# A graph-attention and mixture-of-experts layer: VectorE's weight split moved between two score steps

### What does this kernel compute?

```
q = x @ wq.T + bq ; k = x @ wk.T + bk ; v = x @ wv.T + bv        # x: 384 x 1024
q2 = (q @ wiq.T + biq).reshape(N, H, D).transpose(1, 0, 2)        # H = 16, D = 64
k2 = ... wik, bik ; v2 = ... wiv, biv
scores = einsum('hnd,hmd->hnm', q2, k2) * scale + mask[None]
attn = softmax(scores, axis=-1)
out = einsum('hnm,hmd->hnd', attn, v2)
x = x + out.reshape(N, 1024) @ wo.T + bo
x = x + experts(layernorm(x))        # top 2 of 4, hidden 704
```

### Which lines change?

In the third unit (`m == 2`) of phases with attention VectorE takes `w_ahead`, the low half of the next weight block, after the first of its two score steps instead of ahead of both and of `output_part`. ScalarE and TensorE keep their order.

```diff
             def inner_phase(r, it, i, att_on, tail):
                 for m in range(3):
                     k6 = 3 * i + m
-                    w_ahead(it, k6)
+                    if not (m == 2 and att_on):
+                        w_ahead(it, k6)
                     if m == 2 and tail:
                         output_part(r, 1 - i)
                     if att_on:
                         att_step(r, 1 - i, 2 * m, True, tail, not tail)
+                        if m == 2:
+                            w_ahead(it, k6)
                         att_step(r, 1 - i, 2 * m + 1, True, tail, not tail)
```

### What does the profiler show before the change?

One profiled execution on the slowest core, in us unless ns is written; L12 is line 12 of the kernel. 1 busy time (PEld: TensorE's weight loads), 2 busy tenths in 40 slices (PEclk: granted clock), 3 DMA queues, 4 the chain that ended last, 5 costly groups with the idle time before them and its releaser, 6 DMA issues.

```text
span 512.6 us, 12448 instructions
## 1 busy us (share of the span) xinstructions
PE 486.4 (95%) x4696; PEld 374.6 (73%) x4696; DVE 364.9 (71%) x812; ACT 279.9 (55%) x491; POOL 117.8 (23%) x147
## 2 busy tenths in 40 slices
PE   6998999999999999999988999989999999999986
PEld 6865666666777777677778998648888868887852
DVE  6599885444677777777768287988766776766777
ACT  3654444445677677777777014244555554555641
POOL 6037677720111101001060000500010010000650
PEclk9999999999999999999999999989999999999998
DMA  7779999999998878778869934297898599877923
GB/s 286 264 176 226 204 194 231 211 250 226 279 247 198 175 179 186 173 179 195 197 162 183 194 120 126 78 284 218 224 264 260 166 299 314 240 203 241 314 98 123
DMA packets 161203, 107.47 MB, mean 210 GB/s; under 512 B 104677, under 2 KB 145925, under 8 KB 161161
## 3 DMA queue, kind: packets, MB, share of 16 engines
q1 hardware_dynamic: 154400, 91.76, 71.1%
q0 software_dynamic: 5280, 11.70, 7.3%
q10 hardware_dynamic: 1480, 3.44, 2.0%
HBM read 75.14 MB, written 7.10 MB: 160 GB/s over the span
## 4 chain that ended last, share of the span: by engine, by line
PE 61%; DVE 17%; issue 11%; ACT 8%; DMA 2%; ACTq 1%; DVEq 1%
PE bank L776 22%; PE bank L1148 13%; PE bank L1162 7%; PE bank L975 6%; DVE xn L1609 3%; PE bank L918 2%; PE bank L900 2%; ACT xn L1269 2%; DMA w<-xn 1%; DVE pt L1589 1%; PE bank L750 1%; PE bank L806 1%; ACT w L1413 1%; DVE same L1668 1%; ACT y L1356 1%
## 5 line engine op out<-in xcount | busy, mean ns | idle before, releaser
L776 PE MATMUL bank<-xt_hi,w 128*128 128x384 f16 (+1 forms) x416 | 96.8, 314 | 1.5 <-DMA w<-xn 1.5
L1148 PE MATMUL bank<-xn,w 128*128 128x224 f16 x800 | 95.3, 259 | 1.4 <-DVE kt_hi L2057 1.2
L1148 PEld LDWEIGHTS bank<-xn,w 128*128 128x128 f16 x800 | 76.7, 98 | 3.2 <-DVE kt_hi L2057 2.1
L1836 DVE SCALAR_TENSOR_TENSOR w<-raw,w 128x1024 f16<-128x1024 f32 x45 | 56.0, 1249 | 17.0 <-ACT w L1413 16.7
L776 PE MATMUL bank<-xt_lo,w 128*128 128x384 f16 (+1 forms) x208 | 64.1, 314 | 0.0
L1413 ACT ACTIVATE w<-raw 128x1024 f16<-128x1024 f32 x45 | 47.1, 1053 | 27.7 <-PE bank L1148 25.8
L1609 DVE SCALAR_TENSOR_TENSOR xn<-raw,xn 128x1024 f16<-128x1024 f32 x44 | 53.8, 1223 | 10.7 <-ACT xn L1269 10.1
L776 PEld LDWEIGHTS bank<-xt_hi,w 128*128 128x128 f16 x416 | 39.7, 98 | 24.4 <-DMA w<-xn 1.7
L675 POOL DMA_INDIRECT edge_mask<-val,place x48 | 50.7, 1055 | 21.2 <-issue 14.6
L1269 ACT ACTIVATE xn<-raw 128x1024 f16<-128x1024 f32 x44 | 46.5, 1056 | 1.3 <-DMA w<-xn 0.7
L1333 ACT ACTIVATE probs<-masked,negmax 128x384 f32<-128x384 f32 x48 | 29.5, 615 | 22.3 <-DVE negmax L1740 20.7
(11 more groups left out here) (270 smaller groups left out, 1021.5 us busy)
## 6 DMA issues: line engine op xcount, KB each, us to landing
raw<-in_L_ffn_w SPq DMA_DIRECT2D x62, 512.0 KB, 4.8
raw<-in_L_gnn_wq SPq DMA_DIRECT2D x8, 512.0 KB, 5.2
raw<-in_L_gnn_wk SPq DMA_DIRECT2D x8, 512.0 KB, 4.6
raw<-in_L_gnn_wv SPq DMA_DIRECT2D x8, 512.0 KB, 4.6
raw<-in_L_gnn_wiq SPq DMA_DIRECT2D x8, 512.0 KB, 4.7
raw<-in_L_gnn_wik SPq DMA_DIRECT2D x8, 512.0 KB, 4.6
raw<-in_L_gnn_wiv SPq DMA_DIRECT2D x8, 512.0 KB, 4.1
raw<-in_L_gnn_wo SPq DMA_DIRECT2D x8, 512.0 KB, 4.5
```

The source lines that it names most:

```text
L776: mm = pe.matmul(acc, w[wi][:, k, :], act[ai][:, k, :], start=(k == 0 and wi == 0 and ai == 0), stop=(k == KD - 1 and wi == 1))
L1148: mm = pe.matmul(bank[which][:, 0:CAP], w[wi][:, k, :], xe[ai][:, k, :], start=(k == 0 and wi == 0 and ai == 0), stop=(k == KD - 1 and wi ...
L1836: dve.scalar_tensor_tensor(out=wb[b][1][:].rearrange("p k c -> p (k c)"), in0=raw[slot][:], scalar=W_SCALE, in1=wb[b][0][:].rearrange("p k ...
```

### How fast was the old version?

| | |
|---|---|
| median of three runs | 515.8 us (514.07 to 519.25) |
| the profiled execution, its time | 514.31 us |
| its span in the trace | 512.6 us |
| TensorE (PE) busy | 486.4 us (95%) |
| VectorE (DVE) busy | 364.9 us (71%) |
| ScalarE (ACT) busy | 279.9 us (55%) |
| chain that ended last | PE 61%, DVE 17%, issue 11%, ACT 8% |
| 190 to 210 us: PE, DVE, ACT busy | 19.29, 14.65, 14.71 of 20 us, clock 1.00 |

### What happened to the run time?

New time over old: 1.022, so slower.

The changed kernel took 528.62 us (median of four runs, 527.25 to 529.35) against 516.81 us before in the same comparison: a ratio of 1.022, 95% interval 1.0172 to 1.0267. It is slower by about 12 us. Single executions of a kernel now and then take over 1.5% longer than its fastest one, and one such, 533.57 us, is among the four runs of the kernel with the split moved in the last phase alone. The profiled execution took 528.69 us with a span of 527.0 us, 14.4 us more than the 512.6 of before; that execution of the kernel before (514.31 us) was one of its faster ones, so the traces differ by more than the medians.

What follows compares the result with a forecast made beforehand. The prediction took TensorE as the bound, busy 19.29 us of every 20 where the change acts, with waits for VectorE. A loss of 0.2 us a phase, times seven, added 1.4 us, giving 517.2 us, range 513.5 to 520.0.

Steps and rivals of the forecast that it cites:

- One phase was taken for all, times seven: Phases with both split and attention: each loses 0.2 us (between -0.1 and +0.4), times seven +1.4 us.
- An operation's duration was taken as fixed: VectorE's moved split, one per phase: 1.14 us from its start to the next operation's, nothing added or removed.
- The first score step of the third unit comes earlier by 0.31 us: VectorE, third unit: output part waits for ScalarE's half until 241.35, against 241.66 before; TensorE's wait shrinks 0.56 to 0.25 us.
- The split filled a wait, the second score step of the third unit slips, and the gain is given back in the next phase's first unit: VectorE's wait for ScalarE stays empty; second score step 0.83 us later, value eviction 0.57 us; gain lost next phase.
- The strongest way to a slower end, 521.6 us: Second score step's whole 0.83 us reaches TensorE in seven phases, 5.8 us; slower by over 1% got chance 0.15.

### Why was the prediction wrong?

The main cause of the 12 us is one split in the last phase. Moved behind the first of the third unit's two score steps, it came later and ran into three bias adds of GpSimd, which held it up: it took 6.77 us instead of 1.22. The third output-weight block, which is transposed behind it, landed only when TensorE had stood idle for 9.63 us (1.23 us before), and TensorE then ran its first groups at half clock, 2.5 us more. In the traces the last phase took 45.27 us instead of 34.50. With the last phase alone put back the kernel took 518.96 us; with the split moved in that phase alone it took 529.07 us. With GpSimd's adds started after all the splits, the changed kernel took 524.99 us, its split 1.21 us, TensorE's wait was 4.06 us, and the last phase took 39.81 us. So the adds make 5.5 of the 10.8 us of that phase (3.6 us by the medians of the runs), and the later place of the split alone makes the other 5.3. In the kernel before, the same later adds changed nothing (515.68 against 516.74 us).

Point by point:

- *One phase was taken for all, times seven.* This is the step that failed. The forecast read a phase from the middle of the loop and multiplied what it loses, 0.2 us, by seven; the last phase by itself lost 10.8 us in the trace. The last phase differs in two ways. Its split feeds not a block that is needed three units later but the output projection, which follows at once and begins only when its first three blocks are there; before the change, the block was issued at 260.48, landed 4.3 us later at 264.8, and TensorE began at 264.90, with no time in hand. And GpSimd, which has only copies to issue in the other phases, does 7 us of adds there. Before, the split began 1.56 us ahead of these adds; moved, it began 1.27 us behind their start, and met both.
- *An operation's duration was taken as fixed.* The forecast took the split at 1.14 us, from its start to that of the next operation, wherever it stood; its duration there is 1.22 us. That held wherever no add ran: with the last phase put back no split took over 1.28 us. But the split reads two SBUF tiles (the raw weight and its high half), and so do the adds. While the adds ran, operations of VectorE that read PSUM and one SBUF tile kept their 0.54 and 0.55 us; the split ended 1.09 us behind the last of the three adds, which is nearly its own length, in both traces where it met them, so it seems to have waited for all three and not to have come in between two of them. The page "SBUF — State Buffer" of the Trainium skill, section "Who interferes with whom", says that a VectorE instruction with two SBUF inputs contends with a GpSimd instruction that reads SBUF, and that one with at most one SBUF input, outside the modes that use two ports, does not. This case's trace agrees with both halves: 6.77 us for the one, 0.54 us for the other. That it is the second SBUF input, and not the larger tile of the split (1024 columns against 384), was not tested by a run of its own.
- *The first score step of the third unit comes earlier by 0.31 us.* It came earlier by about 0.03 us, against the end of ScalarE's high half that it waits for. The term left out ScalarE's hand-over to VectorE, 0.28 us from the end of the output part's high half to the start of its low half. TensorE's wait in the third unit fell from 0.56 to 0.52 us, not to 0.25.
- *The split filled a wait, the second score step of the third unit slips, and the gain is given back in the next phase's first unit.* This mechanism held: VectorE now stands idle for 1.13 us ahead of the output part, ScalarE's value eviction lost its 0.26 us of slack, and a new wait of 0.32 us stands at the next phase's second step. Only the size was off: a phase takes 0.47 us longer where 0.2 was taken. The forecast's own figures gave more than it took: 230.98 against 230.29 is 0.69 us late, less the gain of 0.31 is 0.38 us a phase. Six such phases with the last one put back came to 518.96 us, inside the range that was forecast, but the interval of that run tells neither size from the other.
- *The strongest way to a slower end, 521.6 us.* It multiplied the slip of that second score step, 0.83 us, by seven, so it stood on the same step and could not see the last phase either.

What stays open: in the trace of the changed kernel TensorE also waited 2.5 us for a copy of k2 at the start of the second attention phase. The traces of the four other runs wait 0.5 to 1.5 us in all for such copies, at the start of the first or the second attention phase and at most 0.77 us at a time, and that of the kernel before not at all; the cause stays open. With the split moved in the last phase alone the median (529.07, runs from 524.11 to 533.57; 526.91 without the highest) is no lower than with all seven; the runs overlap, and they do not settle what the other six phases add.

### What carries over to other kernels?

When an operation is moved in a loop, look at the last round by itself: what reads its result there, with how much time in hand, and what the other engines do then that they do in no other round. For a VectorE operation with two SBUF inputs, look up what GpSimd runs in the stretch where it will land, and keep long GpSimd adds out of it, or start them after it. An operation that stood in a wait for another engine cost its own engine little; moved behind that wait, it delays what follows there. Here 1.14 us of VectorE's time moved in each phase, and 0.47 us of it reached the length of a phase.

### What did the runs show of the hardware?

Three GpSimd adds of 2.34 us each, one behind the other, held one VectorE operation with two SBUF inputs for about 5.5 us; its end, 1.09 us behind the last add, suggests that it did not get in between them. And idle time of TensorE can cost more than its length: after 9.63 us of waiting, and after 4.06 us just as well, the granted clock was about half (0.50 and 0.53 of full speed), and the next two steps took 6.3 to 6.5 us instead of 3.84. The price is not fixed by the length of the wait: after 9.87 us in the trace with the last phase alone moved they took 5.14 us.
